# Two late groups of the modulated stage moved into the last scans, the propagated product moved forward, the first transfers split

### What is the reference?

```python
x = x + rnn(x, cond)         # h = tanh(h @ Wh + x_t @ Wx + b), 64 steps
x = x + modulated(x, cond)   # w = weight * y, each row normalised; out = w @ E, E = x reshaped to [feature, 64*...]
x = x + gru(x, cond)         # z, r = sigmoid(...); c = tanh(x_t @ .. + (r*h) @ ..); h_new = (1-z)*h + z*c
                             # every fourth step: the next h is tanh(h_new @ Wp + bp)  ("propagated")
x = x + gated(x, cond)       # hid, out = sigmoid(..); mem = x_t@wx + hid*(h@wh); h = out*h + (1-out)*tanh(mem)
```

### Which lines change?

Groups 30 and 31 of the modulated stage (`LATE` and `LATE + 1`) are computed and evacuated inside step 0 of the last scans. The banks of the last eight groups are chosen anew, so that step 0 can start once group 27 is evacuated. In a propagating step the product with Wp goes ahead of the next step's reset input, and its tanh ahead of the conversion of x. At the start, the weights of the first scan and the first two steps of x come as separate transfers, `small` moves to the other queue, the warm-up has 9 matmuls in place of 12, and the input product of step 1 goes behind the state product of step 0. The loads of all eight `L1T` slots go ahead of the stores of the second half, and the norm's matmuls move from step 3 to step 7.

```diff
-X_CHUNKS = ((0, 2), (2, 4), (4, 8), (8, 16), (16, 32), (32, 48), (48, 64))
+X_CHUNKS = ((0, 1), (1, 2), (2, 4), (4, 8), (8, 16), (16, 32), (32, 48), (48, 64))
...
-B_BANKS = (6, 7, 2, 3, 4, 5, 0, 1)
+B_BANKS = (6, 7, 2, 3, 4, 5, 0, 1) * 3 + (7, 0, 1, 2, 6, 5, 3, 4)
+LATE = 2 * NG - 2
+C_AT = 2
...
             for i, (first, end) in enumerate(X_CHUNKS):
-                if i == 4:
+                if i == 1:
+                    sp.dma_start(small[:, :], a["small"]).then_inc(small_loaded, 16)
+                if i == 5:
...
-            for t in range(3):
+            for t in range(SLOTS):
                 load_l1(t)
             for n in range(NG, 2 * NG):
                 store_mod(n)
-            for i in range(MODS):
-                sp.wait_ge(mod_stored[i], 16 * (2 * NG // MODS))
-            for t in range(3, SLOTS):
-                load_l1(t)
...
             for t in range(T):
+                if t + SLOTS == T // 2:
+                    for i in range(MODS):
+                        sp.wait_ge(mod_stored[i], 16 * (2 * NG // MODS))
...
-            act.dma_start(w0[:, :, :, :], a["w0"]).then_inc(w0_loaded, 16)
-            act.dma_start(small[:, :], a["small"]).then_inc(small_loaded, 16)
+            act.dma_start(w0[:, 0, :, :], a["w0"][:, 0, :, :]).then_inc(wx_loaded, 16)
+            act.dma_start(w0[:, 1, :, :], a["w0"][:, 1, :, :]).then_inc(wh_loaded, 16)
...
                 if t < T:                                  # ScalarE
-                    act.wait_ge(x3_ready, t + 1)
-                    nc.scalar.activation(x3_hi[:, t % 2, :], flat(X[:, t, :, :]), ACT.Copy).then_inc(x3_hi_ready, 1)
                     if props(t):
                         act.wait_ge(p_sum, nth_prop(t))
                         gate(pT, P_ps, ACT.Tanh, SP, bp, p_ready)
+                    act.wait_ge(x3_ready, t + 1)
+                    nc.scalar.activation(x3_hi[:, t % 2, :], flat(X[:, t, :, :]), ACT.Copy).then_inc(x3_hi_ready, 1)
...
-            for n in range(NG, 2 * NG):                    # VectorE
+            for n in range(NG, LATE):
                 evacuate(n)
...
+                    if t == 0:                             # between keep and zc
+                        evacuate(LATE)
...
+                    if t == 0:                             # behind the split of the new state
+                        evacuate(LATE + 1)
...
-            keep_warm(12)                                  # TensorE
-            pe.wait_ge(w0_loaded, 16)
+            keep_warm(9)
+            pe.wait_ge(wx_loaded, 16)
             rnn_input(0)
-            rnn_input(1)
             pe.wait_ge(small_loaded, 16)
+            pe.wait_ge(wh_loaded, 16)
...
+                if t == 0:
+                    rnn_input(1)
                 if t + 2 < T:
                     rnn_input(t + 2)
-                if t == 3:
+                if t == 7:
                     pe.wait_ge(squares_ready, 1)
...
-            pe.wait_ge(mod_ready, 2 * NG)
+            pe.wait_ge(mod_ready, B_BANKS.index(C_AT, 3 * 8) + 1)
             reset_input(0)
...
                     part(Z_ps, block_at(Z0 + 1), h2_hi, h2_lo, 0, 12).then_inc(z_sum, 1)
+                if t == 0:
+                    modulate_both(LATE)
+                if s == 0:
+                    pe.wait_ge(mod_ready, 2 * NG)
...
                     part(M_ps, block_at(MX0), x_hi, x_lo, 5, 12)
+                if t == 0:
+                    modulate_both(LATE + 1)
...
-                if t + 1 < T:
-                    reset_input(t + 1)
                 if t < T and props(t):
                     pe.wait_ge(prop_hi, nth_prop(t))
                     part(P_ps, block_at(P0), h2_hi, h2_lo, 0, 8, True)
                     pe.wait_ge(prop_lo, nth_prop(t))
                     part(P_ps, block_at(P0), h2_hi, h2_lo, 8, 12).then_inc(p_sum, 1)
+                if t + 1 < T:
+                    reset_input(t + 1)
```

More of the change, by code:

```diff
@@ L119, in build_kernel @@
         x_loaded = [sem(f"x_loaded{i}") for i in range(len(X_CHUNKS))]
-        w0_loaded = sem("w0_loaded")
+        wx_loaded = sem("wx_loaded")
+        wh_loaded = sem("wh_loaded")
         small_loaded = sem("small_loaded")
@@ L554, in _ @@
                     input_peak(t // 2 + 1)
-                if t == 5:
+                if t == 9:
                     first_guess()
@@ L592, in evacuate @@
                 dve.wait_ge(mod_sum, n + 1)
-                nc.vector.tensor_tensor(mod[:, n % MODS, :, :], banks[B_BANKS[n % 8]][:, :].rearrange("p (l b) -> p l b", b=B),
+                nc.vector.tensor_tensor(mod[:, n % MODS, :, :], banks[B_BANKS[n]][:, :].rearrange("p (l b) -> p l b", b=B),
                                         gain[:, m, :].unsqueeze(1).to_broadcast([P, NL, B]), ALU.mult
@@ L760, in modulate @@
                 m, g = n // NG, n % NG
-                return mm(banks[B_BANKS[n % 8]][:, :], w1T[:, k, m * P:(m + 1) * P], E[:, k, g * 512:(g + 1) * 512],
+                return mm(banks[B_BANKS[n]][:, :], w1T[:, k, m * P:(m + 1) * P], E[:, k, g * 512:(g + 1) * 512],
                           k == 0)
@@ L770, in _, with last_user, modulate_both @@
                 modulate(n, 0)
[L771 to L774, removed]
+            def last_user(n):
+                return max(i for i in range(n) if B_BANKS[i] == B_BANKS[n])
+            def modulate_both(n):
+                pe.wait_ge(mod_ready, last_user(n) + 1)
+                modulate(n, 0)
                 if n < NG:
@@ L777, in _ @@
                 modulate(n, 1).then_inc(mod_sum, 1)
+            for n in range(8):
+                pe.wait_ge(ey_second, n + 1)
+                modulate(n, 1).then_inc(mod_sum, 1)
+            for n in range(8, LATE):
+                modulate_both(n)
             def part(dst, w_at, hi, lo, first, end, begins=False):
@@ L845, in _ @@
                     part(M_ps, block_at(MX0), x_hi, x_lo, 5, 12)
+                if t == 0:
+                    modulate_both(LATE + 1)
+                if s >= 0:
                     pe.wait_ge(latent_hi, s + 1)
```

### What does the profiler show before the change?

How to read it: one execution, slowest core, us unless ns; L and a number is a source line. 1 busy time by engine, 2 the same in 40 slices (tenths; PEclk the granted TensorE clock), 3 DMA queues, 4 the chain that set the end, 5 groups by cost and what they waited for, 6 DMA issues and landing times.

```text
span 732.9 us, 24968 instructions
## 1 busy us (share of the span) xinstructions
PE 711.2 (97%) x10580; PEld 672.2 (92%) x10580; DVE 503.5 (69%) x1188; ACT 426.9 (58%) x1085; POOL 385.0 (53%) x484
## 2 busy tenths in 40 slices
PE   9999999699899999999999999999999999999996
PEld 9999998244799999999999999999999999999995
DVE  3686642663477777777777777777777777777775
ACT  2336435600366666666666766666666666666663
POOL 1400092000176666666676766767666667667663
PEclk9999999899999999999999999999999999999998
DMA  9964535254301010101010110101010110100010
GB/s 365 393 221 157 158 130 174 88 201 171 116 17 46 24 46 16 47 16 48 22 46 23 39 46 24 46 17 46 17 53 16 46 40 22 46 2 32 2 38 23
DMA packets 44240, 56.40 MB, mean 77 GB/s; under 512 B 2913, under 2 KB 36449, under 8 KB 43105
## 3 DMA queue, kind: packets, MB, share of 16 engines
q1 hardware_dynamic: 43552, 53.75, 20.7%
q10 hardware_dynamic: 576, 1.06, 0.4%
HBM read 29.63 MB, written 25.17 MB: 75 GB/s over the span
## 4 chain that ended last, share of the span: by engine, by line
PE 91%; DVE 3%; ACT 2%; DMA 2%; issue 1%; POOL 0%; SPq 0%; DVEq 0%; POOLq 0%; ACTq 0%
PE bank L716 91%; ACT bank L428 2%; DMA x_rows<-X 2%; DVE h_hi L606 1%; DVE h_lo L633 1%; DVE p_state L606 1%; DMA E<-x_rows 0%; ACT outT L428 0%; POOL x_lo L392 0%; SPq L253 0%; SPq L244 0%; POOL X L385 0%; ACT cT L428 0%; POOL oh L389 0%; DVE E L583 0%
## 5 line engine op out<-in xcount | busy, mean ns | idle before, releaser
L716 PE MATMUL bank<-x_hi,W_hi 128*128 128x128 f16 x1536 | 219.9, 219 | 4.1 <-POOL x_lo L392 2.6
L716 PE MATMUL bank<-x_hi,W_lo 128*128 128x128 f16 x1536 | 219.9, 219 | 0.0
L716 PE MATMUL bank<-h_hi,W_hi 128*128 128x128 f16 x1340 | 186.5, 220 | 0.8
L716 PE MATMUL bank<-h_hi,W_lo 128*128 128x128 f16 x1340 | 186.4, 220 | 0.0
L716 PEld LDWEIGHTS bank<-x_hi,W_hi 128*128 128x128 f16 x1536 | 150.3, 98 | 5.5 <-POOL x_lo L392 3.0
L716 PEld LDWEIGHTS bank<-x_hi,W_lo 128*128 128x128 f16 x1536 | 150.5, 98 | 0.0
L716 PE MATMUL bank<-x_lo,W_hi 128*128 128x128 f16 x1536 | 148.7, 219 | 0.0
L428 ACT ACTIVATE bank<-bank,small,undo_sum 128x128 f32<-128x128 f32 x286 | 106.5, 430 | 69.6 <-PE bank L716 68.7
L716 PEld LDWEIGHTS bank<-h_hi,W_hi 128*128 128x128 f16 x1340 | 131.2, 98 | 3.4 <-DVE h_hi L606 3.4
L716 PE MATMUL bank<-h_lo,W_hi 128*128 128x128 f16 x1340 | 130.0, 219 | 3.5 <-DVE h_lo L633 3.5
L716 PEld LDWEIGHTS bank<-h_hi,W_lo 128*128 128x128 f16 x1340 | 131.6, 98 | 0.0
(11 more groups left out here) (95 smaller groups left out, 1292.8 us busy)
## 6 DMA issues: line engine op xcount, KB each, us to landing
l_rows<-mod SPq DMA_DIRECT2D x32, 256.0 KB, 2.0
L1T<-l_rows SPq DMA_DIRECT2D x64, 128.0 KB, 2.1
x_rows<-X SPq DMA_DIRECT2D x30, 256.0 KB, 3.0
E<-x_rows SPq DMA_DIRECT2D x30, 256.0 KB
out_x<-X SPq DMA_DIRECT2D x15, 512.0 KB, 2.6
X<-in_x SPq DMA_DIRECT2D x3, 2048.0 KB, 26.1
E<-in_w SPq DMA_DIRECT2D x1, 1792.0 KB, 17.4
E<-in_w SPq DMA_DIRECT2D x1, 1536.0 KB, 12.1
```

The lines of the kernel that those rows point to most:

```text
L716: return nc.tensor.matmul(dst, lhsT, rhs, start=start, stop=True, skip_group_check=True)
```

### How long did it take before?

| what | value |
|---|---|
| time, median of 3 runs | 733.86 us (732.12 to 734.25) |
| the profiled execution's own time | 734.74 us |
| span of the profiled execution | 732.9 us |
| TensorE matmul (PE) busy | 711.2 us, 97% of the span, 10,580 records |
| VectorE (DVE) busy | 503.5 us, 69% |
| ScalarE (ACT) busy | 426.9 us, 58% |
| GpSimd (POOL) busy | 385.0 us, 53% |
| chain that ended last | PE 91%, DVE 3%, ACT 2%, DMA 2%, issue 1% |

### Faster or slower?

Change in run time: -1.7%.

The changed kernel takes 720.89 us (median of 4 runs, 719.63 to 723.45) against 733.88 us before: a ratio of 0.983, 95% interval 0.9804 to 0.9856, about 13 us. The forecast was 727.4 us with a range of 724.8 to 729.8; the gain is about twice the 6.4 us of the forecast.

A forecast was written before the change was run, and what follows sets the result against it. The prediction took TensorE, busy for 97% of the span, to bound the kernel; gains of 0.7 + 3.4 + 2.3 = 6.4 us would turn 733.86 into 727.4 us, 8 in 10 between 724.8 and 729.8.

The forecast's parts named there:

- Propagation: In the last scans' propagating steps: moving the product earlier removes TensorE's fifteen 0.23 us waits for h_lo, net about 2.3 us.
- What comes back: In each propagating step: the earlier product waits for its own h_lo, giving back up to 0.1 us each time.
- Modulated stage into step 0: Between the modulated stage's last group and the gated scan's first products: two late groups fill TensorE's idle time, about 3.4 us.
- Start: At the kernel's start: with three warm-up matmuls fewer, real records take their place at the slow rate, about 0.7 us.
- The way to a slower end: Behind the shortened warm-up: a gap keeps TensorE slow some five more scan steps, giving 736.5 us; chance of slower 0.02.

### Why was the prediction wrong?

The main cause of the outcome is the propagating step, every fourth step of the last scans, in which the next state passes through the product with Wp and a tanh. With the product ahead of the reset input on TensorE and its tanh ahead of the conversion of x on ScalarE, and nothing else changed, the kernel took 726.04 us against 734.26: 8.2 of the 13 us. With these two orders alone put back in the changed kernel it took 728.97 us, 8.1 above the full change. The rest of the change together is worth 5.3 us by the same run.

- **Propagation, forecast 2.3 us, measured 8.2: this step failed, by its size.** The forecast took TensorE's listed wait for h_lo, 0.23 us fifteen times or 3.5 us in all, as everything that the propagating steps lose, and had no wait for h_hi at all. The mechanism was right: the product earlier, the tanh sooner (forecast some 0.5 us, 0.60 us in the traces, counted from the start of the out gate's activation), the wait gone. But a record of a matmul is 0.22 us long while a stream of them starts every 0.056 us, so a record's end lies about 0.16 us behind the time at which the next one could have started. Idle time counted from that end is short of every gap by as much. The gap ahead of h_lo was 0.39 us and was listed as 0.23. The gap ahead of h_hi was 0.22 us; only 0.05 of it lies behind the record's end, and no wait was listed. Together they are 0.61 us, 15 times, 9.2 us. The page before had it, on the weight loads:

```profile
L716 PEld LDWEIGHTS bank<-h_hi,W_hi 128*128 128x128 f16 x1340 | 131.2, 98 | 3.4 <-DVE h_hi L606 3.4
...
L716 PEld LDWEIGHTS bank<-h_lo,W_hi 128*128 128x128 f16 x1340 | 88.6, 98 | 6.0 <-DVE h_lo L633 6.0
```

  The last number of each line is idle time put down to that releaser: 3.4 and 6.0 us, 0.23 and 0.40 each time, within 0.01 us of the distances between starts; 9.4 in all, against 3.5 on the rows of the matmuls. The Trainium skill (Perfetto Trace Analysis, "Tensor Engine Instruction (MATMUL, LD_WEIGHTS)") says that the end of a matmul in the profile is computed from its size and not observed, and (TensorE: Matmul & The Clock Gate, "Step-by-step: what each phase is for") that the drain of one matmul overlaps the next one's fill. The trace agrees with the overlap: records 0.22 us long that start 0.056 us apart.
- **What comes back, forecast up to 0.1 us each time: about 0.055.** The earlier product waits for its own h_lo from 247.27 to 247.32 in step 7 of the changed kernel.
- **Modulated stage into step 0, forecast 3.4 us, measured 3.55 in the trace.** This term was worked out from distances between starts (10.79 us less 132 matmuls of 0.056) and not from listed waits, and it held. The two late groups fill the places where TensorE stood for r and for c, the wait for the last evacuation is gone, and the longer chain of the state inside the step is covered by the inputs of step 1.
- **Start, forecast 0.7 us, in the traces about 1 us, and not for the forecast's reason alone.** The data were there when the shorter warm-up ended: the first input products start at 4.98 us in place of 6.26, without a gap. The last tanh of the first scan starts at 114.67 us in place of 115.72. The forecast let the slow rate, in which the first matmuls start 0.21 us apart and not 0.11, end at the same time in both kernels. It ended at 6.96 us before and at 6.34 after, but that difference cannot be put down to the change: in three other kernels with the old start (with the product's place, the whole propagation part or VectorE's order changed) it ended at 4.67, 4.87 and 5.51 us. In these three the norm's matmuls, still in step 3, then waited 0.6, 0.8 and 0.2 us for the squares of the weights (`w1sq`); this is the longest of the three waits:

```profile
PE bank L716 <- POOL w1sq L328: 0.8, 1, 0.8
```

  The forecast did not count such a wait, and with the norm in step 7 neither trace has it. All four traces of the old start come to the last tanh at 115.42 to 115.72 us, the two of the new start (without and with the propagation part) at 114.56 and 114.67. How much of this is the warm-up's and how much the norm's stays open. Behind the scan the last stores and loads of x rows took 12.57 us in the changed kernel and 12.03 before, which took half of the gain back; the other four traces have 12.02 to 12.61 with either start, so this is scatter. The modulated stage began at 136.05 to 136.34 us with the old start and at 134.90 and 135.58 with the new one: the term is between 0.5 and 1.4 us, and not the cause of the miss. With the 3.55 us of step 0 it makes 4.0 to 5.0 us, within the interval (3.8 to 6.3) of the 5.3 that the rest of the change is worth by time.
- **The way to a slower end, a gap behind the shortened warm-up that keeps TensorE at the slow rate for five more steps, did not occur.**

The product's move alone does not bring the 8.2 us: with the product moved on TensorE but the tanh still behind the conversion of x, the kernel took 732.18 us, only 2.1 less than before. The tanh's move alone was not measured. With VectorE alone changed, so that h_lo is formed ahead of the float32 copy of the propagated state (`p_state`), it took 729.55 us; four steps of the last scans fell from 33.46 to 33.13 us, by 0.33, more than the 0.23 that the list of waits had for that gap.

### What carries over to other kernels?

Where matmuls are short and pipelined, measure a stall by the distance between the starts of two matmuls less the spacing of the stream, or by the idle time of the weight loads, never by the idle time behind a matmul's record; a gap shorter than the record's overhang (0.16 us here) doesn't show there at all. A stall of a few tenths of a microsecond that comes back in every fourth step can be worth more than a gap of 3 us that comes once: here 8.2 us against 3.55. When a product is moved forward to start its consumer sooner, look at what stands ahead of that consumer in its own engine's order: here the product's move alone brought 2.1 of the 8.2 us.

### What did the runs show of the hardware?

The records of a pair of neighbouring operations on ScalarE overlap. With the product moved but the tanh still behind the conversion of x, the tanh's data were ready, and it started 0.32 us behind the start of the conversion, whose record is 0.42 us long. A pair on VectorE in the kernel before shows the same: h_hi at 253.77 and p_state at 254.17, with records of 0.48. So in these pairs, too, a record's end is later than the time at which the next operation starts, and a bound taken from it is wrong by about 0.1 us.

The time at which the first matmuls of an execution go over from 0.21 to 0.11 us between starts is not fixed by the program: with the same start it was 4.67, 4.87, 5.51 and 6.96 us in four traces, with matmuls in an unbroken stream from 1.35 us until then. A forecast that hangs on this time can be off by half of this spread, an estimated 1 us, for that reason alone.
